# Decay in two fp32r parts, weight sums by accumulating DMA, and another order of TensorE's work in a chunk

### What is the reference?

```python
zxbcdt = x @ w_in.T                     # z, xs, Bs, Cs, dt
xBC = silu(conv(xBC) + conv_b)
dt = softplus(dt + dt_bias); a = dt * A
cs = cumsum(a)                          # within a chunk of 128
Ldec = where(tri, exp(cs[q] - cs[k]), 0)
Yd = ((Cc @ Bc.T) * Ldec) @ Xdt
states = sum over q of dec_end * Bc * Xdt
S = exp(cs[-1]) * S + states            # from chunk to chunk
Yo = Cc @ prev * exp(cs)
y = (Yd + Yo + D * xh) * silu(z)
h = res + y @ w_out.T
...
# third sub-layer: each query head uses the value of its group, 4 heads to a group
x = x @ (sum over groups g of weight_v[g].T @ (sum over r of weight_proj[:, g, r].T))
```

### What was edited?

The decay is kept as a high and a low fp32r part (`decay_hl`), GpSimd builds `atri` for both (twice as wide), and each fp32 matmul on it becomes two fp32r ones. The raw buffers for `weight_proj` and GpSimd's sums are gone: SyncE loads the first of the four matrices of all groups into `wps`, and six DMAs issued by GpSimd add the other three, each in two halves. The load of the fifth piece of `w_in` is now issued after those of `w_out`; `gamma` shares its place with `ln1`. In a chunk, `project(c - 1)` now stands before `mixed(c)`.

```diff
--- before.py
+++ after.py
@@ -122,16 +122,17 @@
     raw = [place(f"raw{s}", [2 * KD * P])[0] for s in range(4)]
     xn = [place(f"xn{u}", [D])[0] for u in range(2)]
     rb = [place(f"rb{u}", [D])[0] for u in range(2)]
+    ln1_at = here[0]
     ln1, _ = place("ln1", [D])
     ln2, _ = place("ln2", [D])
-    gamma, _ = place("gamma", [D])
+    gamma, _ = place("gamma", [D], at=ln1_at)
     beta, _ = place("beta", [D])
     ident, _ = place("ident", [P])
     tri, _ = place("tri", [P])
-    after, _ = place("after", [P])
+    after, _ = place("after", [P], F32R)
     below, _ = place("below", [P], F32R)
     ident_r, _ = place("ident_r", [P], F32R)
-    ones, _ = place("ones", [P])
+    ones, _ = place("ones", [P], F32R)
     conv_w, _ = place("conv_w", [NCONV, TAPS])
     conv_b, _ = place("conv_b", [NCONV])
     heads_in, _ = place("heads_in", [3, NH])
@@ -145,6 +146,7 @@
     dts = [place(f"dts{i}", [NT, NH])[0] for i in range(6)]
     dt_sp, _ = place("dt_sp", [NT, NH])
     decay, _ = place("decay", [NT, NH])
+    decay_hl, _ = place("decay_hl", [NT, 2, NH], F32R)
     to_end, _ = place("to_end", [NT, NH])
     ends, _ = place("ends", [2, NT, NH])
     stat, _ = place("stat", [BATCH, 6])
@@ -172,11 +174,8 @@
     acc[1], e = place("acc1", [T], at=e)
     wv, e = place("wv", [NKV, D], at=e)
     wps, e = place("wps", [NKV, D], at=e)
-    wpraw = [None, None]
-    wpraw[0], e = place("wpraw0", [2, D], at=e)
-    wpraw[1], e_mix = place("wpraw1", [2, D], at=e)
-    atri, e = place("atri", [NH, P], at=e_z)
-    Bt, e = place("Bt", [2, P], at=e)
+    e_mix = e
+    atri, e = place("atri", [2 * NH, P], F32R, at=e_z)
     Xdt, e = place("Xdt", [2, NH, P], at=e)
     assert e <= e_z + 2 * T * 4
     wo_hi, e = place("wo_hi", [KD, D], F32R, at=e_z + 2 * T * 4)
@@ -190,6 +189,7 @@
     xsD, e = place("xsD", [NH, P], at=e)
     y_hi, e = place("y_hi", [NH, P], F32R, at=e)
     y_lo, e = place("y_lo", [NH, P], F32R, at=e)
+    Bt, e = place("Bt", [2, P], at=e)
     end = max(e, e_mix)
 
 
@@ -212,7 +212,7 @@
     bank = [nc.alloc_psum_tensor(f"bank{i}", [P, 512], F32) for i in range(8)]
 
     names = """small_in x_in0 x_in1 x_in2 x_in3 lat_in fc1_in wv_in gains_in
-        raw_in0 raw_in1 raw_in2 raw_in3 w_hi0 w_hi1 w_hi2 w_hi3 w_lo0 w_lo1 w_lo2 w_lo3 wp_in0 wp_in1 wp_summed
+        raw_in0 raw_in1 raw_in2 raw_in3 w_hi0 w_hi1 w_hi2 w_hi3 w_lo0 w_lo1 w_lo2 w_lo3 wp_first wp_added0 wp_added1
         consts pads small_split dve_step pool_step
         xn_done tr_mm xT_hi_done xT_lo_done xres_done
         e2_mm e2_done lat_mm lat_done p1_mm p1_done conv_done conv_silu dtT_mm dtT_done dt_mm dt_v dt_exp
@@ -280,21 +280,13 @@
             sp.dma_start(lat_fc1[:, :, :], t["fc1"]).then_inc(S["fc1_in"], 16)
             load_win(2)
             load_win(3)
-            for i, gain in enumerate((ln2, gamma, beta)):
-
-                wait(sp, "xn_done", 1)
-                load_gain(i + 1, gain)
+            load_gain(1, ln2)
+            load_gain(3, beta)
+            sp.dma_start(wps[:, :, :], t["wp"][0]).then_inc(S["wp_first"], 16)
             sp.dma_start(wv[:, :, :], t["wv"]).then_inc(S["wv_in"], 16)
-
-            def load_wp(i):
-
-                wait(sp, "wp_summed", i - 1)
-                sp.dma_start(wpraw[i % 2][:, :, :], t["wp"][i]).then_inc(S[f"wp_in{i % 2}"], 16)
-
-            for i in range(2 * NKV):
-                load_wp(i)
-                if i == 12:
-                    load_win(4)
+            wait(sp, "xn_done", NT)
+            load_gain(2, gamma)
+
             def load_up(b, p, s):
 
                 w = b.mats * KD * P
@@ -319,6 +311,7 @@
 
             load_wout(0)
             load_wout(1)
+            load_win(4)
             for s in range(2):
                 load_up(blocks[0], 0, s)
             for b in blocks:
@@ -354,16 +347,16 @@
             def select(out, op, base, cm, step):
 
                 pool.wait_ge(S["pool_step"], 1)
-                pool.affine_select(out=out[:, :], in_=ones[:, :], compare_op=op, fill=0.0, base=base,
+                pool.affine_select(out=out[:, :], in_=ones[:, :].bitcast(F32), compare_op=op, fill=0.0, base=base,
                                    pattern=[[step, P]], channel_multiplier=cm).then_inc(S["consts"], 1)
 
-            pool.memset(ones[:, :], 1.0).then_inc(S["pool_step"], 1)
+            pool.memset(ones[:, :].bitcast(F32), 1.0).then_inc(S["pool_step"], 1)
             select(ident, ALU.is_equal, 0, 1, -1)
             select(ident_r, ALU.is_equal, 0, 1, -1)
             select(tri, ALU.is_ge, 0, -1, 1)
             select(after, ALU.is_gt, 0, 1, -1)
             pool.wait_ge(S["consts"], 4)
-            pool.tensor_scalar(below[:, :], after[:, :], MASKED, None, ALU.mult).then_inc(S["consts"], 1)
+            pool.tensor_scalar(below[:, :], after[:, :].bitcast(F32), MASKED, None, ALU.mult).then_inc(S["consts"], 1)
             pool.memset(xBC[:, :, 0:TAPS - 1], 0.0).then_inc(S["pads"], 1)
 
             def lo(slot, use, src, hi, dst):
@@ -384,31 +377,19 @@
             lo_win(0)
             lo_win(1)
 
-            adds = [0]
-
-            def sum_wp(i):
-
-                g, half = i // 2, i % 2
-                pool.wait_ge(S[f"wp_in{i % 2}"], 16 * (i // 2 + 1))
-                for r in range(2):
-                    if half == 0 and r == 0:
-                        continue
-                    if half == 0:
-                        ins = pool.tensor_tensor(wps[:, g, :], wpraw[0][:, 0, :], wpraw[0][:, 1, :], ALU.add)
-                    else:
-
-                        pool.wait_ge(S["wp_summed"], adds[0])
-                        if r == 1:
-                            pool.wait_ge(S["pool_step"], 2 + g)
-                        ins = pool.tensor_tensor(wps[:, g, :], wps[:, g, :], wpraw[1][:, r, :], ALU.add)
-                    if half == 1 and r == 0:
-                        ins.then_inc(S["pool_step"], 1)
-                    else:
-                        adds[0] += 1
-                        ins.then_inc(S["wp_summed"], 1)
-
-            for i in range(2 * NKV):
-                sum_wp(i)
+            def add_wp(r, half):
+
+                if r == 1:
+                    wait(pool, "wp_first", 16)
+                else:
+                    wait(pool, f"wp_added{half}", 16 * (r - 1))
+                at = slice(half * NKV // 2, (half + 1) * NKV // 2)
+                pool.dma_start(wps[:, at, :], t["wp"][r][:, at, :], accum_op=ALU.add
+                               ).then_inc(S[f"wp_added{half}"], 16)
+
+            for r in range(1, 4):
+                for half in range(2):
+                    add_wp(r, half)
             for s in range(2):
                 lo_up(blocks[0], 0, s)
 
@@ -416,7 +397,9 @@
             def decays(c):
 
                 wait(pool, "e_mm", c - 1)
-                pool.tensor_tensor(atri[:, :, :], heads(tri[:, :]), per_head(decay[:, c, :]), ALU.mult
+                a = decay_hl[:, c, :, :].rearrange("p a h -> p (a h)").bitcast(F32)
+                pool.tensor_tensor(atri[:, :, :], tri[:, :].unsqueeze(1).to_broadcast([P, 2 * NH, P]),
+                                   a.unsqueeze(2).to_broadcast([P, 2 * NH, P]), ALU.mult
                                    ).then_inc(S["atri_done"], 1)
 
             def skip(c):
@@ -1010,9 +993,12 @@
             link(dve.tensor_scalar(v[:, :, :], v[:, :, :], 0.0, None, ALU.max))
             link(dve.scalar_tensor_tensor(out=dt_sp[:, :, :], in0=pw[:, :, :], scalar=2.0, in1=v[:, :, :],
                                           op0=ALU.mult, op1=ALU.add))
-            dve.scalar_tensor_tensor(out=decay[:, :, :], in0=dt_sp[:, :, :], scalar=-1.0,
-                                     in1=neg_A[:, :].unsqueeze(1).to_broadcast([P, NT, NH]),
-                                     op0=ALU.mult, op1=ALU.mult).then_inc(S["a_done"], 1)
+            link(dve.scalar_tensor_tensor(out=decay[:, :, :], in0=dt_sp[:, :, :], scalar=-1.0,
+                                          in1=neg_A[:, :].unsqueeze(1).to_broadcast([P, NT, NH]),
+                                          op0=ALU.mult, op1=ALU.mult))
+            link(dve.tensor_copy(decay_hl[:, :, 0, :], decay[:, :, :]))
+            dve.tensor_tensor(decay_hl[:, :, 1, :], decay[:, :, :], decay_hl[:, :, 0, :].bitcast(F32), ALU.subtract
+                              ).then_inc(S["a_done"], 1)
 
             def lo_wout(i):
                 s = 2 + i
@@ -1375,7 +1361,8 @@
             pe.wait_ge(S["p1_done"], 20)
             pe.wait_ge(S["wv_in"], 16)
             def mix_group(g):
-                pe.wait_ge(S["wp_summed"], 2 * (g + 1))
+                if g % (NKV // 2) == 0:
+                    pe.wait_ge(S[f"wp_added{g // (NKV // 2)}"], 48)
                 for n in range(KD):
                     ins = pe.matmul(bank[MIX_BANKS[n]][:, :], wv[:, g, n * P:(n + 1) * P], wps[:, g, :],
                                     start=(g == 0), stop=(g == NKV - 1))
@@ -1387,8 +1374,8 @@
 
                     pe.wait_ge(S["a_done"], 1)
```

(26 more changed lines are left out.)

### What did one profiled run look like?

One profiled execution on the slowest core, in us unless ns is written; L12 is line 12 of the kernel. 1 busy time (PEld: TensorE's weight loads), 2 busy tenths in 40 slices (PEclk: granted clock), 3 DMA queues, 4 the chain that ended last, 5 costly groups with the idle time before them and its releaser, 6 DMA issues.

```text
span 792.3 us, 9815 instructions
## 1 busy us (share of the span) xinstructions
PE 741.6 (94%) x3232; PEld 577.6 (73%) x3232; DVE 359.4 (45%) x778; ACT 278.8 (35%) x485; POOL 255.1 (32%) x174
## 2 busy tenths in 40 slices
PE   3899699999899999999999999999999999999991
PEld 1577554667688888888887888888877876787770
DVE  5678831599711111122118611213116894542477
ACT  2322424664322321231225522321233665324432
POOL 2177530564122440252234022540224211422431
PEclk9999899999999999999999999999999999999996
DMA  7545500200022200220120022200021001200002
GB/s 267 224 138 183 186 1 0 80 1 1 0 80 80 67 13 0 80 80 1 53 79 27 10 71 79 79 1 27 28 65 27 1 0 54 53 1 26 1 27 79
DMA packets 16962, 45.03 MB, mean 57 GB/s; under 512 B 2209, under 2 KB 2209, under 8 KB 16801
## 3 DMA queue, kind: packets, MB, share of 16 engines
q1 hardware_dynamic: 16928, 44.62, 17.1%
HBM read 42.51 MB, written 2.10 MB: 56 GB/s over the span
## 4 chain that ended last, share of the span: by engine, by line
PE 76%; DVE 8%; DMA 5%; POOL 4%; issue 3%; ACT 3%; SPq 1%; ACTq 0%; POOLq 0%; DVEq 0%
PE bank L1284 22%; PE bank L1286 22%; PE bank L1285 22%; PE bank L1380 4%; DMA wpraw<-in_wp 3%; POOL wps L403 2%; PE bank L1293 2%; DMA lat_fc<-in_fc 1%; DVE rt L922 1%; PE bank L1329 1%; PE bank L1405 1%; PE bank L1410 1%; DVE acc L984 1%; PE bank L1429 1%; PE bank L1427 1%
## 5 line engine op out<-in xcount | busy, mean ns | idle before, releaser
L1284 PE MATMUL bank<-xT_hi,up_hi 128*128 128x512 f32 x544 | 215.0, 395 | 12.1 <-DVE up_lo L969 6.5
L1286 PE MATMUL bank<-xT_hi,up_lo 128*128 128x512 f32 x544 | 213.3, 392 | 0.0
L1285 PE MATMUL bank<-xT_lo,up_hi 128*128 128x512 f32 x544 | 213.3, 392 | 0.0
L372 POOL TENSOR_TENSOR up_lo<-raw,up_hi 128x1024 fp32r<-128x1024 f32 (+1 forms) x35 | 74.8, 2140 | 245.4 <-ACT up_hi L521 245.2
L1125 DVE TENSOR_TENSOR hT<-sg,bank 128x512 f32 (+1 forms) x66 | 45.2, 687 | 226.9 <-PE bank L1286 204.8
L472 POOL TENSOR_TENSOR st_lo<-hT,st_hi 128x512 fp32r<-128x512 f32 (+2 forms) x56 | 83.8, 1502 | 154.8 <-ACT st_hi L714 154.7
L1284 PEld LDWEIGHTS bank<-xT_hi,up_hi 128*128 128x128 f32 x544 | 103.2, 190 | 36.1 <-DVE up_lo L969 7.1
L1285 PEld LDWEIGHTS bank<-xT_lo,up_hi 128*128 128x128 f32 x544 | 103.1, 190 | 21.6 <-issue 0.2
L1286 PEld LDWEIGHTS bank<-xT_hi,up_lo 128*128 128x128 f32 x544 | 103.0, 189 | 21.7
L695 ACT ACTIVATE sg<-bank 128x512 f32<-128x512 f32 x66 | 39.3, 597 | 189.9 <-PE bank L1286 189.9
L1284 PE MATMUL bank<-wd_hi,st_hi 128*128 128x512 f32 x264 | 103.5, 392 | 0.6 <-POOL st_lo L472 0.4
(11 more groups left out here) (157 smaller groups left out, 889.7 us busy)
## 6 DMA issues: line engine op xcount, KB each, us to landing
wpraw<-in_wp SPq DMA_DIRECT2D x16, 512.0 KB, 3.6
raw<-in_up_M SPq DMA_DIRECT2D x14, 512.0 KB, 3.4
raw<-in_up_F SPq DMA_DIRECT2D x11, 512.0 KB, 3.2
raw<-in_down_M SPq DMA_DIRECT2D x7, 512.0 KB, 3.4
raw<-in_w_in SPq DMA_DIRECT2D x5, 512.0 KB, 5.3
raw<-in_down_F SPq DMA_DIRECT2D x5, 512.0 KB, 3.5
xres<-in_x SPq DMA_DIRECT2D x4, 512.0 KB, 7.6
wv<-in_wv SPq DMA_DIRECT2D x1, 2048.0 KB, 10.6
```

The costliest lines, as they stand in the source:

```text
L372: pool.tensor_tensor(dst, src, hi.bitcast(F32), ALU.subtract).then_inc(S[f"w_lo{slot}"], 1)
L1284: pe.matmul(out, s_hi, m_hi, start=first, stop=False)
L1285: pe.matmul(out, s_hi, m_lo, start=False, stop=False)
L1286: return pe.matmul(out, s_lo, m_hi, start=False, stop=last)
```

### What were the times without the change?

| | before |
|---|---|
| median of 3 runs | 796.36 us (795.74 to 796.6) |
| the profiled execution | 794.14 us, span 792.3 us |
| granted TensorE clock, mean | 0.985 |
| PE busy | 741.6 us (94%), 3232 matmuls |
| DVE busy | 359.4 us (45%) |
| ACT busy | 278.8 us (35%) |
| POOL busy | 255.1 us (32%) |
| PE, 149.5 to 192.7 us (five of the eight chunks) | 43.2 us busy of 43.2 |
| DVE, in the same stretch | 36.9 us busy of 43.2 |

### What did the forecast say?

The prediction counted TensorE's idle time and slow clock at the fifth piece of w_in (-6.5 us) and the chunk loop, all TensorE before, then set by the path of y (+9.5 us). Sum +3, so 799.5 us, range 790 to 806.

### Faster or slower?

New time over old: 1.0172, so slower.

The changed kernel takes 809.04 us (median of 4 runs, 808.91 to 810.9), against 796.05 us for the kernel before on the same chip: a ratio of 1.0172, 95% interval 1.0151 to 1.0192. The predicted time was 799.5 us, with a range of 790 to 806.

The account below looks back on a forecast made before the run.

Parts of the forecast that it names:

- the direction: Whole kernel: the change makes it slower, by +3 us; chances slower 0.60, faster 0.27, within 0.2% 0.13.
- the loop through the output: Chunk loop: projection, mixing, then y through three engines before the next projection, about 5.1 us from mixing's end.
- basic period: Chunk loop: time per chunk in the new order, becoming 9.7 us with 2.8 of projection and 1.8 of mixing.
- three terms, 3.3, 0.63 and 1.27: Chunk loop after mixing: gated y 3.3 us later, then y_hi 0.63 and y_lo 1.27 us, about 5.1 in all.
- the loop's term: Chunk loop: chunks 2 to 6 lose about 1.1 us each, first and last pass about 2 each: +9.5 us.
- the last pass: End of the chunk loop: no scores to cover the wait for y, so a loss of about 2 us.
- the early term: Fifth piece of w_in: VectorE gets there 4.5 us sooner and most of the slow clock goes: -6.5 us.
- The other side: Chunk loop: y returns within the cover, TensorE stays full, keeping 5.9 us besides the early gain: 784 us; faster 0.27.

### Why was the prediction wrong?

**The cause.** The new order of TensorE's work in a chunk (scores of the next, projection of the last, then mixing) made the kernel slower. With the old order and everything else of the change kept, the kernel took 784.07 us instead of 809.04; put alone into the kernel before, the new order took it from 795.6 to 817.2 us. Each output must pass from mixing through VectorE, ScalarE and GpSimd to the projection, a path of 4.9 us. In the old order the projection of the chunk before and the mixing of the next chunk also lay in between: in the kernel before, 9.66 us passed from the end of mixing to the projection of its output, and TensorE was never idle in them. In the new order only 3.3 us of scores and state work cover the path.

**Right: the direction, the loop through the output and its basic period.** The prediction had the output back 5.1 us after mixing (its three terms, 3.3, 0.63 and 1.27, add up to 5.2) and a period of 9.7 us; measured were 4.94 and 9.57 us in chunks where nothing else interfered. It said that the work saved by the split would only lengthen the wait. That is shown: with the new order the period is 9.57 us with the fp32 decay and with the split one, and TensorE's wait is 0.89 and 1.68 us.

**Wrong: the loop's term, +9.5 us.** The prediction let chunks 2 to 6 lose 1.1 us each and the first and last pass about 2 each. By the two traces the weight product starts 8.8 us earlier and the first matmul behind the chunk loop 14.3 us later (213.08 against 198.75), so the loop lost 23.1 us. Two things were missing from the sum.

- A second wait ahead of the projection. It reuses the PSUM bank that VectorE must first add to x, and at chunks 4 and 6 VectorE does that only after a norm's second half. The prediction followed the output alone and treated VectorE as free. These two waits were 4.61 and 4.76 us, where the output alone cost about 1.7: some 6 us more.
- The clock. After waits of 4.61, 4.76 and 3.47 us the projections took 4.98, 4.41 and 5.28 us instead of 2.85, at a mean granted clock of 0.55, 0.61 and 0.50: 6.1 us more. The prediction had read this very effect off the early wait of the kernel before, 6.0 us idle and then 0.51, and did not carry it over to the loop, not even to the wait of the last pass, which it foresaw.

With the 9.5 us these make 21.6 of the 23.1. The last pass waited 3.47 us, where it was to lose about 2 in all; that leaves little unexplained.

With four residual buffers instead of two, so that the sum comes ahead of the norm, the wait for the sum was gone and two of the three slow projections were fast again: 799.62 us, 9.4 us less. This is the size of the first point together with most of the second. By its trace the 15.5 us that still lie between that kernel and the one with the old order belong to the path of the output (TensorE waits 14.2 us for it), VectorE's norm on it in one chunk (a period of 11.0 us), and one last slow projection.

**Undersized: the early term, -6.5 us.** The start of the weight product moved by 8.8 us, and the moved sums and loads alone, in the old order, took the kernel from 795.61 to 785.96 us. The prediction named both causes but let VectorE come only 4.5 us sooner, so that some idle time and some of the slow clock stayed. In the traces the low part of the fifth piece of `w_in`, for which TensorE had waited, was ready 9.0 us sooner (81.2 against 90.2), and TensorE did not wait for it at all. Some 6.1 of these came from the earlier load, as ScalarE started on the piece at 73.16 instead of 79.24, and 2.9 from a faster VectorE; no run separates the two. A convolution step of 128x1024 took 2.19 us at the median beside GpSimd's additions, and 1.285 us without them, for all eighteen. Traffic of the DMAs is not the reason: from 36 to 76 us their engines were 52% busy in the kernel before and 100% in the changed one. The Trainium skill, GPSIMD Engine Reference, Specifications, says that GpSimd shares its SBUF interfaces with VectorE (SBUF is the on-chip memory of the operands) and that instructions of VectorE with two SBUF inputs contend; the trace agrees, with 2.19 against 1.285 us. The accumulating DMAs made TensorE wait nowhere in the changed kernel, as forecast; with the old order put back the load beside them came late, and TensorE waited 2.2 us.

**The other side, 784 us.** The prediction's other case was a quick path of the output and a full TensorE. The old order with the rest of the change has that time, 784.07 us, but not for that reason: it came from the order, and TensorE was not full there (46.7 of 50 us busy). Of the 5.9 us of TensorE work that the split saves, 1.9 us were gained at the median (784.07 against 785.96 with the fp32 decay); the intervals of these two kernels overlap, so 1.9 is a rough figure. Part of the rest went to waits for VectorE's sums and norms, 2.7 us instead of 0.3, as VectorE was close to full (45.4 of 50 us busy) and GpSimd's wider decay product held up a norm instruction for 1.82 us instead of 0.96. About 1.3 us went to the late load. How much each cost was not tested by itself.

### What carries over to other kernels?

Before work is put ahead of something else on TensorE, list every wait of the piece that moves forward, the buffer that it overwrites as well as the data that it reads, and set for each its path through the other engines against the TensorE work that is left to cover it. A new idle time of several microseconds costs twice: the wait itself, and the matmuls behind it at half the clock, here 1.6 to 2.4 us for each of three waits. When a change saves time on the limiting engine, look at once at the next one, here VectorE, and try parts that act in different stages separately: here a gain of about 12 us and a loss of 25 came in one edit.

### What did the runs show of the hardware?

- VectorE instructions with two SBUF inputs slowed down beside GpSimd's elementwise instructions: 2.19 instead of 1.285 us for 128x1024 fp32 beside additions, and a norm instruction of 128x2, 0.16 us by itself, took 0.96 us beside a GpSimd product of 1.04 us and 1.82 us beside one of 1.89 us. In the kernel before, the last convolution step ran after GpSimd's additions had ended at 94.2 us, and it alone in its group of three took 1.285 us.
- Six DMAs from GpSimd with an addition, 1 MB each, landed 11.2 us after issue at the median, two at a time and with other loads beside them; between 36 and 76 us the core moved 249 GB/s, with the accumulating queue holding 76.7% of the engines' time. GpSimd was recorded for 0.86 us at an issue, instead of the 1.3 to 2.3 us of each of 24 additions before.
- Waits of about 3.5 us and more before a projection were followed by the lower clock, in the changed kernel and in the two others with the new order; waits of 1.7 and 2.6 us were not.
